# Linear attention: a chunk's state products issued ahead of the wait for masked scores

### Which function is being tuned?

```python
def _L0_attn_a_ref(x, Wq, Wk, Wv, Wo):        # x: (4, 512, 256), 16 heads of 128, 4 key/value heads
    q = (x @ Wq.T).reshape(bsz, seq_len, H, HD).transpose(0, 2, 1, 3)
    ...
    q = q * cos + _rotate_half(q) * sin
    k = k * cos + _rotate_half(k) * sin
    k = jnp.repeat(k, REP, axis=1)
    v = jnp.repeat(v, REP, axis=1)
    qf = jax.nn.elu(q) + 1.0
    kf = jax.nn.elu(k) + 1.0
    ...
    def step(carry, inp):
        state, z = carry
        q_s, k_s, v_s = inp
        state = state + k_s[..., :, None] * v_s[..., None, :]
        z = z + k_s
        num = jnp.einsum('bhe,bhed->bhd', q_s, state)
        den = jnp.einsum('bhe,bhe->bh', q_s, z)[..., None] + EPS
        return ((state, z), num / den)
    ...
    return out @ Wo.T
```

### Which lines change?

The wait for the masked scores (`masked`) moves from the head of `outputs` to behind the state products. The four state products are issued one after another, then the wait, then the four value products; before, each head's state product was followed by its value product. A bank holds two heads, so the state product of the first head in a bank alone carries `start=True`, and the program's check of accumulation groups is skipped for both lines. In the first chunk of a sequence there are no state products, and the order is as before.

```diff
             def outputs(b, g, ch, first):
                 G = b * AG + g
                 n = G * BT + ch
-                pe.wait_ge(masked, n + 1)
                 if not (first and ch == 0 and g == 0):
                     pe.wait_ge(normed, n)
                 if ch > 0:
                     pe.wait_ge(st_read, G * (BT - 1) + ch)
+                    for h in range(REP):
+                        nc.tensor.matmul(o4[:, h // 2, h % 2, :], qf[:, g % 2, h, ch * P:(ch + 1) * P],
+                                         st[:, (ch - 1) % 2, :], start=(h % 2 == 0), stop=False,
+                                         skip_group_check=True)
+                pe.wait_ge(masked, n + 1)
                 for h in range(REP):
-                    bank = o4[:, h // 2, h % 2, :]
-                    if ch > 0:
-                        nc.tensor.matmul(bank, qf[:, g % 2, h, ch * P:(ch + 1) * P], st[:, (ch - 1) % 2, :],
-                                         start=True, stop=False)
-                    last = nc.tensor.matmul(bank, sc[:, h, :], v[:, g % 2, ch, :], start=(ch == 0), stop=True)
+                    last = nc.tensor.matmul(o4[:, h // 2, h % 2, :], sc[:, h, :], v[:, g % 2, ch, :],
+                                            start=(ch == 0), stop=True, skip_group_check=True)
                 last.then_inc(out_psum, 1)
```

### What did one profiled run look like?

The page is one execution under the profiler, slowest core; times in us unless marked ns, Lnnn a source line. Parts: engine busy times, 40 slices in busy tenths (PEclk is TensorE's granted clock), DMA queues, the critical chain, the costliest instruction groups (busy, mean ns, idle before and its releaser), DMA issues. The chain is left out here.

```text
span 2032.3 us, 31842 instructions
## 1 busy us (share of the span) xinstructions
PE 1906.1 (94%) x10704; PEld 1404.5 (69%) x10704; DVE 1275.7 (63%) x3034; ACT 857.4 (42%) x1395; POOL 313.4 (15%) x417
## 2 busy tenths in 40 slices
PE   5999989999979999999997999999998999999998
PEld 3666666666647788888875666666656768888887
DVE  5657566666567655555557777777765756555554
ACT  2333333333335543333432466666654544333432
POOL 2212222222100000001005411121100000011000
PEclk9999999999989999999998999999999999999999
DMA  9400000000031623131102011111111152313111
GB/s 329 147 1 1 1 1 0 0 0 1 1 123 29 154 70 100 46 98 53 45 15 68 24 39 37 36 40 38 36 28 55 43 143 71 100 44 106 43 43 56
DMA packets 66067, 115.02 MB, mean 57 GB/s; under 512 B 14250, under 2 KB 30762, under 8 KB 65580
## 3 DMA queue, kind: packets, MB, share of 16 engines
q1 hardware_dynamic: 65964, 113.66, 19.9%
HBM read 82.76 MB, written 24.04 MB: 53 GB/s over the span
## 5 line engine op out<-in xcount | busy, mean ns | idle before, releaser
L2157 DVE CUSTOM_DVE_ANT_0 b_ps_scores<-b_ps_scores,b_mask_wide 128x384 f32<-128x384 f32 (+3 forms) x512 | 245.0, 512 | 98.9 <-PE b_ps_scores L1895 93.0
L2298 ACT ACTIVATE b_exp<-b_ps_by_keys 128x512 f32<-128x512 f32 (+1 forms) x352 | 185.1, 576 | 149.5 <-PE b_ps_by_keys L1926 149.3
L1634 POOL CAST f_low_rank_stack<-f_soft_stack 64x1024 fp32r<-64x1024 f32 x64 | 71.2, 1113 | 808.3 <-PE f_ps_up L1116 669.8
L536 POOL TENSOR_TENSOR a_roped<-a_roped,a_rope_sin 128x512 f32<-128x512 f32 x80 | 123.8, 1547 | 413.1 <-DVE a_rope_sin L435 413.1
L1503 ACT ACTIVATE f_hidden_high<-f_gated 128x512 fp32r<-128x512 f32 (+1 forms) x120 | 76.0, 633 | 245.8 <-PE f_ps_down_low L1141 123.0
L1895 PE MATMUL b_ps_scores<-b_k_stack,b_q_stack_one 128*128 128x384 f32 (+3 forms) x512 | 176.1, 386 | 1.3
L1503 ACT ACTIVATE f_low_rank_stack<-xT 64x1024 fp32r<-64x1024 f32 x128 | 135.3, 1057 | 54.6 <-DVE xT L1331 53.0
L307 PE MATMUL a_ps_proj<-xT,a_w_qkv 128*128 128x512 f32 x320 | 153.7, 604 | 4.7 <-DVE a_rope_sin L435 4.5
L1297 DVE TENSOR_TENSOR f_hidden_low<-f_gated,f_hidden_high 128x512 fp32r<-128x512 f32 (+1 forms) x120 | 82.8, 690 | 110.4 <-ACT f_hidden_high L1503 109.8
L1924 PE MATMUL b_ps_by_keys<-b_q_stack_neg,b_k_stack_one 128*128 128x256 f32 (+3 forms) x512 | 148.8, 342 | 0.7 <-ACT b_q_stack_neg L2275 0.5
L1133 PE MATMUL f_ps_y<-f_w_high,f_hidden_high 128*128 128x256 f32 (+1 forms) x480 | 138.2, 288 | 1.6 <-DVE f_hidden_low L1297 1.4
(11 more groups left out here) (274 smaller groups left out, 4683.3 us busy)
## 6 DMA issues: line engine op xcount, KB each, us to landing
f_scalar_rows<-scalars SPq DMA_DIRECT2D x64, 256.0 KB
soft_rows<-f_softT SPq DMA_DIRECT2D x8, 1024.0 KB, 7.1
f_soft_rows<-soft_rows SPq DMA_DIRECT2D x32, 256.0 KB, 3.2
b_k_stack_one<-b_k_stack SPq DMA_DIRECT2D x128, 64.0 KB, 2.0
f_scalar_rows<-scalars SPq DMA_DIRECT2D x64, 96.0 KB, 2.4
b_q_stack_one<-b_q_stack SPq DMA_DIRECT2D x128, 48.0 KB
w_copy<-in_w1p SPq DMA_DIRECT2D x1, 4800.0 KB, 26.9
e_first_layer<-in_w SPq DMA_DIRECT2D x1, 3840.0 KB, 38.1
```

What stands on the lines that cost most here:

```text
L536: nc.gpsimd.tensor_tensor(t1[:, r, :], t1[:, r, :], t2[:, r, :], ALU.add).then_inc(summed, 1)
L2157: nc.vector.tensor_tensor_reduce(bank, bank, mask_s[:, S - (qi + 1) * P:S], -1.0, 3e38, ALU.add, ALU.min, nmax[:, qi, h:h + 1]).then_inc(m ...
L2298: nc.scalar.activation(ex[:, kj % 2, h0:h0 + nh, 0:N], p_ps[u % NPB][:, 0:nh * N].rearrange("p (h n) -> p h n", h=nh), ACT.Exp)\
```

### What were the times without the change?

| | |
|---|---|
| median of 3 runs | 2036.05 us (2028.94 to 2036.11) |
| profiled execution | 2034.09 us, span 2032.3 us |
| TensorE busy over the span | 1906.1 us (94%) |
| VectorE busy | 1275.7 us (63%) |
| ScalarE busy | 857.4 us (42%) |
| GpSimd busy | 313.4 us (15%) |
| TensorE busy, 130 to 230 us | 92.19 of 100 us |
| VectorE busy, 130 to 230 us | 63.51 of 100 us |
| granted clock, 130 to 540 us | 1.00 of full speed |

### What happened to the run time?

The edit saved 1.5% of the run time.

With the change the kernel takes 2004.63 us (median of 4 runs, 2003.65 to 2006.22) against 2036.08 us (4 runs, 2028.94 to 2038.68): 31.4 us less, ratio 0.985, interval 0.9837 to 0.9863.

A forecast was written before the change was run, and what follows sets the result against it. TensorE was taken to bound the linear-attention stage. A 27.8 us wait, plus at most 4.8 us, less perhaps 0.1 us per chunk, gave about 27 us; less 4 us given back, 23 us: 2013 us, range 2005 to 2025 us.

The forecast's parts named there:

- TensorE bounds the stage: Linear-attention stage, roughly 30 to 550 us of the span: TensorE bounds the kernel there.
- The rival: Linear-attention stage: VectorE's rope, feature and divide pace chunks; gain returns as wait for divided outputs; 2041 us; slower 0.03.
- the products just cover the wait: TensorE's chunks: four state products take about 0.9 us, almost covering waits of 0.87 and 0.47 us in two chunks.
- a weight load behind the wait: Value products on TensorE: their weight load now stands behind the wait, costing perhaps 0.1 us per chunk.
- What a wait costs: Before a chunk's first state product: TensorE waits 27.8 us in 45 waits for VectorE's masked scores, work could fill it.
- What goes back: VectorE's divide, behind a query feature waiting for ScalarE's exponential: 4 us taken off, most hidden by a projection.
- The forecast gain: Whole kernel: about 27 us from filling the wait, less 4 us given back, 23 us expected.

### Why was the prediction right, and what it mis-sized?

**The main cause.** The kernel took 31.4 us less because the four state products, which need nothing from VectorE, now run while TensorE would have waited for the masked scores. With the products grouped in the same way but the wait left first, the kernel took 2034.4 us against 2034.2 us before, so the order of the products is worth nothing by itself. With two of the four products ahead of the wait it took 2016.8 us: the gain grows with the work that is put there. With the wait removed altogether (the value products reading a constant) it took 1993.8 us. So the wait's whole price was 40.4 us, of which the change recovers about three quarters. Four groups in the middle of the stage, at full clock in every trace, say the same without the noise of the rest: 135.0 us before, 135.0 us grouped, 130.0 us with two products ahead, 127.7 us with four, 125.0 us without the wait.

**That TensorE bounds the stage: right, except in its last group.** Time taken out of its queue came out of the stage. The period of a group in mid-stage fell from 32.78 to 30.90 us. The rival, that VectorE's chain paces the chunks, would have returned the gain as a wait for the divided outputs; that wait went only from 6.6 to 9.4 us. In the program's last group, which has no projections of a next one between its products, the rival holds: TensorE waits three times 1.1 to 1.5 us for the divided outputs and shows no wait for the masked scores, and the group took 31.3 us before (538.81 to 570.06 us) and 31.5 us after (511.74 to 543.22 us).

**That the products just cover the wait: right in most chunks.** The prediction had 0.9 us of products against waits of up to 0.87 us. In the chunk with that wait the value products start 217.63 - 216.60 = 1.03 us after the state products, against 0.89 us where the scores are there early (209.92 - 209.03 us for four value products), so 0.14 us is left. The longest waits were 1.2 us, though. There the products do not reach:

```profile
304.05 0.48 PE L341 MATMUL a_ps_out<-a_state,a_q_features 128*128 128x129 f32 x2 [1.17 <-DVE a_masked_scores L453]
```

in the kernel before, and after

```profile
289.82 1.16 PE L343 MATMUL a_ps_out<-a_v_tokens_ones,a_masked_scores 128*128 128x129 f32 x8 [0.20 <-DVE a_masked_scores L454]
```

The prediction charged 0.1 us for a weight load behind the wait in every chunk. It is paid only where the scores are late, one chunk in most groups; a wait that is already met costs nothing visible.

**What a wait costs: too small.** This is the term that was mis-sized. The prediction took the 27.8 us of the idle column. But a pair of passes is shown 0.39 us long while the next pair can start 0.22 us after it, so idle time is counted only from 0.17 us behind the point where the next start was due. In the wait of 0.87 us the starts of before are 227.23 - 225.97 = 1.26 us apart against 0.22 us with no wait: 1.04 us lost, not 0.87. Over 45 waits the missing 0.17 us is about 7.6 us. The Trainium skill, TensorE: Matmul & The Clock Gate, Single matmul latency, puts the time that a bf16 product takes beyond its columns at about 166 ns at full clock; the 0.17 us of overlap of these float32 passes agrees, but the profile's ends of products are modelled, so this is no second measurement. The Trainium skill, Perfetto Trace Analysis, Identifying the Most-Contended Engine, says that TensorE's busy share is no good measure of how near a kernel is to its limit, because matmuls are pipelined; in this trace the same overlap, 0.39 us shown at a pitch of 0.22 us, makes the idle time too small.

**What goes back: right in kind, too small.** The prediction took off 4 us because VectorE's divide stands behind a query feature that waits for ScalarE's exponential. Timed by starts, the chunks with state products took 9.0 us less in four groups of mid-stage, but the four groups only 7.3 us less. So about 1.7 us goes back in each batch, some 7 us in four; the wait for the divided outputs shows only 2.8 us of it, since it too leaves out the first 0.17 us of each. With that one feature moved behind the divide the kernel took 2000.6 us, 4.0 us less, and four groups in mid-stage 1.5 us less, so this is the main cause of the give-back. The prediction looked for it in the chunk with the 0.87 us wait. There the divide did lose its slack to the feature, but the projection mostly covered it; the give-back lies behind a group's last chunk.

**The sum.** The forecast gain was 27 - 4 = 23 us. A steady batch (four groups in mid-stage) gained 7.3 us, which makes 29.2 us for four: about 36 us from the products and 7 us given back. Both terms were too small, by about 9 and 3 us, and the errors partly cancel. In the two profiled executions the stage as a whole, from the projection of the second group's values (32.41 and 30.49 us) to the last residual add (570.06 and 543.22 us), is only 24.9 us shorter, since the first group gained just 0.4 us and the last two together 1.3 us; in the first, TensorE's granted clock from 41 to 47 us was 0.50 against 0.72 before. That this figure lies so near 23 us is luck. The other 5.2 us of the 30.1 us between these executions come from code that did not change. Of them 1.9 us arose ahead of the stage, where a projection behind the same wait of 2.78 us took 3.60 us before and 1.98 us after, at a higher granted clock (0.89 against 1.00 from 16 to 32 us). The other 3.3 us arose behind the stage: from the last residual add to the end it is 1462.2 us before and 1459.0 us after, and 1460.7 to 1462.7 us in the four variants. So of the 8.4 us between the forecast and the median, the steady batches put 6 us down to the change, and the stage as a whole 2 us. Whether the differences outside the steady batches belong to these executions alone or come with the changed kernel stays open; no run here was made for it.

### What carries over to other kernels?

Look at what stands behind an engine's longest recurring wait and needs nothing from it: moving that ahead of the wait gained 29 to 31 us here, moving half of it about 17 us, and reordering without moving the wait nothing. Size such a gain on TensorE by the starts of the instructions around the wait, since idle time left out 0.17 us of each here. Then look at the engine that is fed next for work that stands ahead of its answer while waiting for a third engine; moving that was worth another 4 us. Compare a stretch in mid-stage at the same granted clock beside the whole time: two kernels of equal time agreed there to 0.05 us, where the parts outside the stage, with the same code in all of them, differed by two to four microseconds between executions.

### What did the runs show of the hardware?

- A semaphore wait in the middle of a stream of products, already met when TensorE reaches it, shows no gap: eight state passes and eight value passes, with the wait between them, start 0.89 us apart (208.14 and 209.03 us). That is 0.11 us a pass, as where no wait stands between.
- Alternating between two kinds of product for each head and running four of a kind in a row have the same pitch, 0.22 us a pair of passes, and two open accumulations in one PSUM bank do not change it. The second head in a bank does not carry the start flag. The Trainium skill, PSUM — Partial Sum Buffer, The four PSUM rules, says that a product with this flag clears the marks of a whole bank, and that an unmarked element is overwritten; the new order leans on this, and no run here put the flag on the second head.
- In the first chunk of the program a wait of 1.57 us, after others of 1.91 and 2.04 us with little work between, was followed by several microseconds at 1.2 GHz: the four value products took 2.09 us and the projection behind them 3.62 us. In the kernel before, with much the same waits (1.58 and 1.92 us), the value products took 2.09 us too and the projection 2.49 us. Without the wait of 1.57 us they took 1.06 and 1.88 us.
